# Two chained graph layers on one core: a row block's closing operations placed one by one, six units of work moved between sweeps

## The edit

Eight of the 14 extras stay in turn 7; the other six (row block 0, column blocks 4 to 6) become the first units of sweep 2, which grows from 58 to 64. The inverse square root of a row block's end is taken apart: `value`, `recip`, `square`, `fix`, `rstd` and `shift` have each a lag of their own. All lags are new; those of most steps of the last three row blocks are longer. The three layers and the merge of row block 7 follow TensorE's half units 4, 7, 10 and 13 of sweep 2 in place of 1, 2, 3 and 4. The low part's wait for the load goes (it waits for the high part, which waited for the load).

```diff
-EXTRA = {v: [(0, (v - 4) // UPC, v % UPC)] for v in range(4, UPB)}
-EXTRA[UPB - 1] += [(0, 6, 0), (0, 6, 1)]
-VISITS2 = [(1, range(1, 7)), (2, range(2, 4)), (0, range(7, 8)), ...
+EXTRA = {v: [(0, (v - 4) // UPC, v % UPC)] for v in range(4, 4 + 4 * UPC)}
+VISITS2 = [(0, range(4, 7)), (1, range(1, 7)), (2, range(2, 4)), (0, range(7, 8)), ...
-STEP_NAMES = ("aggregate", "out", "relu", "add", "stats", "moments", "sqrt", "root", "rstd", "norm")
+STEP_NAMES = ("aggregate", "out", "relu", "add", "stats", "moments", "value", "sqrt", "recip", "square", "fix", "rstd",
+              "shift", "norm")
 LAGS = [
-    (4, 4, 8, 10, 11, 12, 14, 15, 16, 18),
-    (4, 4, 8, 10, 11, 12, 14, 15, 16, 18),
-    (4, 4, 8, 10, 11, 12, 14, 15, 16, 18),
-    (4, 4, 8, 10, 11, 12, 14, 15, 16, 18),
-    (4, 4, 8, 10, 11, 12, 14, 15, 16, 18),
-    (4, 4, 7, 8, 9, 10, 11, 12, 12, 13),
-    (4, 4, 6, 7, 7, 8, 8, 8, 8, 9),
-    (1, 1, 3, 5, 6, 7, 8, 9, 10, 11),
+    (3, 2, 8, 9, 10, 11, 11, 13, 14, 14, 15, 17, 18, 20),
+    (4, 3, 9, 10, 11, 12, 13, 15, 15, 16, 18, 18, 19, 21),
+    (4, 3, 9, 10, 11, 12, 13, 15, 16, 17, 20, 20, 20, 24),
+    (4, 4, 8, 10, 11, 12, 15, 17, 18, 19, 20, 22, 22, 24),
+    (4, 4, 8, 12, 13, 14, 15, 16, 16, 17, 18, 18, 19, 21),
+    (4, 4, 8, 12, 13, 13, 18, 18, 19, 19, 19, 19, 19, 21),
+    (4, 4, 9, 11, 13, 14, 14, 15, 16, 16, 17, 17, 20, 20),
+    (1, 1, 6, 8, 12, 13, 13, 14, 15, 18, 18, 18, 21, 22),
 ]
-LAST_PE = {"degree": 0, "layer0": 1, "layer1": 2, "layer2": 3, "merge": 4}
+LAST_PE = {"degree": 0, "layer0": 4, "layer1": 7, "layer2": 10, "merge": 13}
 ...
             def low(n, to):
                 hi, lo, c = to
-                dve.wait_ge(s_raw[n % RAW_SLOTS], loads(n))
 ...
-            def invert(r, call, q=0):
-                base = call * ROOT_STEPS + 1
+            def reciprocal(r, call, q=0):
                 dve.wait_ge(s_sqrt[q], call + 1)
                 nc.vector.reciprocal(r, sroot[q]).then_inc(s_root[q], 1)
-                dve.wait_ge(s_root[q], base + 1)
+
+            def square(r, call, q=0):
+                dve.wait_ge(s_root[q], call * ROOT_STEPS + 2)
                 nc.vector.tensor_tensor(fix[q], r, r, ALU.mult).then_inc(s_root[q], 1)
 ...
-                    if at["root"] == m:
+                    if at["value"] == m:
+                        variance(s_ln2[q], base, q)
+                    if at["recip"] == m:
                         if p >= 2:
                             dve.wait_ge(s_fin, p - 1)
-                        invert(rstd[q][:, :], *end_root(p))
+                        reciprocal(rstd[q][:, :], call, q)
+                    if at["square"] == m:
+                        square(rstd[q][:, :], call, q)
+                    if at["fix"] == m:
+                        times_value(call, q)
                     if at["rstd"] == m:
-                        newton(rstd[q][:, :], s_ln2[q], *end_root(p))
+                        correct(rstd[q][:, :], s_ln2[q], call, q)
+                    if at["shift"] == m:
 ...
```

More of the change, by code:

```diff
@@ L30 @@
 TURN = [[(b, u) for b in [*range(g, NB), *range(g)] for u in range(UPC)] for g in range(NB)]
-EXTRA = {v: [(0, (v - 4) // UPC, v % UPC)] for v in range(4, UPB)}
-EXTRA[UPB - 1] += [(0, 6, 0), (0, 6, 1)]
-VISITS2 = [(1, range(1, 7)), (2, range(2, 4)), (0, range(7, 8)), (2, range(4, 7)), (1, range(7, 8)), (3, range(3, 5)),
+EXTRA = {v: [(0, (v - 4) // UPC, v % UPC)] for v in range(4, 4 + 4 * UPC)}
+VISITS2 = [(0, range(4, 7)), (1, range(1, 7)), (2, range(2, 4)), (0, range(7, 8)), (2, range(4, 7)), (1, range(7, 8)), (3, range(3, 5)),
            (7, range(7, 8)), (3, range(5, 6)), (2, range(7, 8)), (3, range(6, 8)), (5, range(5, 8)), (6, range(6, 8)),
@@ L69 @@
 STEPS2 = max(at["norm"] for at in STEP_AT) + 1
-assert all(STEP_AT[p]["rstd"] <= STEP_AT[p + 2]["add"] for p in range(NB - 2))
+assert all(STEP_AT[p]["shift"] <= STEP_AT[p + 2]["add"] for p in range(NB - 2))
 assert all(STEP_AT[p]["norm"] <= STEP_AT[p + 1]["norm"] for p in range(NB - 1))
@@ L508, in _, with times_value, correct, invert @@
             fix = [root[q][:, 2 * JT:3 * JT] for q in range(2)]
-            def invert(r, call, q=0):
-                base = call * ROOT_STEPS + 1
+            def reciprocal(r, call, q=0):
                 dve.wait_ge(s_sqrt[q], call + 1)
                 nc.vector.reciprocal(r, sroot[q]).then_inc(s_root[q], 1)
-                dve.wait_ge(s_root[q], base + 1)
+            def square(r, call, q=0):
+                dve.wait_ge(s_root[q], call * ROOT_STEPS + 2)
                 nc.vector.tensor_tensor(fix[q], r, r, ALU.mult).then_inc(s_root[q], 1)
-            def newton(r, done, call, q=0):
-                base = call * ROOT_STEPS + 1
-                dve.wait_ge(s_root[q], base + 2)
+            def times_value(call, q=0):
+                dve.wait_ge(s_root[q], call * ROOT_STEPS + 3)
                 nc.vector.scalar_tensor_tensor(out=fix[q], in0=fix[q], scalar=-0.5, in1=value[q],
                                                op0=ALU.mult, op1=ALU.mult).then_inc(s_root[q], 1)
-                dve.wait_ge(s_root[q], base + 3)
+            def correct(r, done, call, q=0):
+                dve.wait_ge(s_root[q], call * ROOT_STEPS + 4)
                 nc.vector.scalar_tensor_tensor(out=r, in0=fix[q], scalar=1.5, in1=r,
                                                op0=ALU.add, op1=ALU.mult).then_inc(done, 1)
+            def invert(r, call):
+                reciprocal(r, call)
+                square(r, call)
+            def newton(r, done, call):
+                times_value(call)
+                correct(r, done, call)
             def split_weights():
@@ L566, in moments, with variance @@
                 ins.then_inc(s, 1)
+            def variance(s, base, q=0):
                 dve.wait_ge(s, base + 3)
@@ L655, in _ @@
                         moments(s_ln, (g - 1) * LN_STEPS)
+                        variance(s_ln, (g - 1) * LN_STEPS)
                     if v == TURN_DVE["root"]:
@@ L695, in _ @@
                     moments(s_ln, h * LN_STEPS)
+                    variance(s_ln, h * LN_STEPS)
                 if m == LAST_DVE["invert"]:
@@ L720, in _ @@
                         moments(s_ln2[q], base, q)
-                    if at["root"] == m:
+                    if at["value"] == m:
+                        variance(s_ln2[q], base, q)
+                    call, _ = end_root(p)
+                    if at["recip"] == m:
                         if p >= 2:
                             dve.wait_ge(s_fin, p - 1)
-                        invert(rstd[q][:, :], *end_root(p))
+                        reciprocal(rstd[q][:, :], call, q)
[3 more added lines that the diff above has]
+                        times_value(call, q)
                     if at["rstd"] == m:
-                        newton(rstd[q][:, :], s_ln2[q], *end_root(p))
+                        correct(rstd[q][:, :], s_ln2[q], call, q)
+                    if at["shift"] == m:
                         dve.wait_ge(s_ln2[q], base + 4)
```

## The computation

```python
def conv(x, a, eps, W, b):              # three layers
    ax = a @ x
    h = ax + (1.0 + eps[0]) * ax
    for i in range(3):
        h = relu(h @ W[i].T + b[i])
    return h
out1, out2 = conv(x, adj, eps1, W1, b1), conv(x2, adj, eps2, W2, b2)
h = layernorm(x + concatenate((out1, out2), axis=1) @ Wm.T + bm)
d = sum(adj, axis=1) ** -0.5
y = relu((d[:, None] * adj * d[None, :]) @ h @ W)
return layernorm(h + y)
```

## Baseline

| | before |
|---|---|
| median time of three runs, us | 617.24 |
| profiled execution: own time, us | 617.92 |
| profiled execution: span, us | 616.1 |
| TensorE busy, us (share) | 594.9 (97%) |
| VectorE busy, us (share) | 500.8 (81%) |
| ScalarE busy, us (share) | 299.8 (49%) |
| mean DMA rate over the span | 182 GB/s |
| granted TensorE clock, mean | 0.995 |

### Profiler output for the unedited kernel

One profiled execution on the slowest core, in us unless ns is written; L12 is line 12 of the kernel. 1 busy time (PEld: TensorE's weight loads), 2 busy tenths in 40 slices (PEclk: granted clock), 3 DMA queues, 4 the chain that ended last, 5 costly groups with the idle time before them and its releaser, 6 DMA issues.

```text
span 616.1 us, 7584 instructions
## 1 busy us (share of the span) xinstructions
PE 594.9 (97%) x2704; PEld 487.5 (79%) x2704; DVE 500.8 (81%) x791; ACT 299.8 (49%) x409; POOL 4.7 (1%) x13
## 2 busy tenths in 40 slices
PE   8999999999999999999999999999999999999982
PEld 5787787888888888888888888888888877888761
DVE  5999999989798868786868586757667986779994
ACT  5644733643454255225522442225644557558874
POOL 0000000000000000000000000000000000000001
PEclk9999999999999999999999999999999999999997
DMA  8965764653455335433533253344475587789931
GB/s 315 336 222 196 223 219 136 194 168 118 137 187 166 125 109 193 142 106 113 189 108 123 92 194 103 103 137 136 143 245 197 200 289 230 266 264 339 323 134 68
DMA packets 32853, 112.30 MB, mean 182 GB/s; under 512 B 3952, under 2 KB 4592, under 8 KB 32816
## 3 DMA queue, kind: packets, MB, share of 16 engines
q1 hardware_dynamic: 31968, 109.73, 52.9%
q0 software_dynamic: 560, 1.84, 0.8%
q10 hardware_dynamic: 288, 0.26, 0.1%
HBM read 109.71 MB, written 2.10 MB: 181 GB/s over the span
## 4 chain that ended last, share of the span: by engine, by line
PE 72%; DVE 16%; issue 5%; DMA 3%; ACT 3%; SPq 1%; DVEq 0%; ACTq 0%
PE sum L738 16%; PE sum L739 16%; PE sum L740 16%; PE ah L738 5%; PE ah L739 5%; PE ah L740 5%; DVE a_lo L483 5%; DVE rowacc L500 3%; DVE x_lo L483 2%; DMA raw<-adj 2%; PE mix L772 2%; PE mlp L754 1%; PE mlp L753 1%; PE mlp L756 1%; DMA part<-x 1%
## 5 line engine op out<-in xcount | busy, mean ns | idle before, releaser
L343 ACT ACTIVATE a_hi<-raw 128x1024 fp32r<-128x1024 f32 x161 | 169.3, 1060 | 214.5 <-PE ah L740 149.5
L483 DVE TENSOR_TENSOR a_lo<-raw,a_hi 128x1024 fp32r<-128x1024 f32 x161 | 195.5, 1221 | 69.1 <-ACT a_hi L343 68.2
L738 PE MATMUL sum<-a_hi,x_hi 128*128 128x512 f32 x512 | 201.3, 393 | 3.2 <-DVE a_lo L483 3.2
L740 PE MATMUL sum<-a_hi,x_lo 128*128 128x512 f32 x512 | 199.4, 389 | 0.0
L739 PE MATMUL sum<-a_lo,x_hi 128*128 128x512 f32 x512 | 199.3, 389 | 0.0
L500 DVE TENSOR_TENSOR rowacc<-rowacc,raw 128x1024 f32<-128x1024 f32 x120 | 146.3, 1219 | 0.1
L738 PEld LDWEIGHTS sum<-a_hi,x_hi 128*128 128x128 f32 x512 | 96.2, 188 | 24.9 <-issue 3.6
L740 PEld LDWEIGHTS sum<-a_hi,x_lo 128*128 128x128 f32 x512 | 96.1, 188 | 20.3
L739 PEld LDWEIGHTS sum<-a_lo,x_hi 128*128 128x128 f32 x512 | 96.2, 188 | 19.6 <-issue 0.2
L738 PE MATMUL ah<-a_hi,hs_hi 128*128 128x512 f32 x132 | 51.6, 391 | 0.1
L483 DVE TENSOR_TENSOR x_lo<-raw,x_hi 128x1024 fp32r<-128x1024 f32 x38 | 45.4, 1219 | 7.7 <-ACT x_hi L343 7.7
(11 more groups left out here) (85 smaller groups left out, 512.1 us busy)
## 6 DMA issues: line engine op xcount, KB each, us to landing
raw<-adj SPq DMA_DIRECT2D x199, 512.0 KB, 3.4
res<-x SPq DMA_DIRECT2D x7, 256.0 KB, 5.4
part<-x SPq DMA_DIRECT2D x7, 256.0 KB, 6.1
out<-res POOLq DMA_DIRECT2D x7, 256.0 KB, 2.3
wts<-weights SPq DMA_DIRECT2D x1, 576.0 KB, 5.4
raw<-adj SPq DMA_DIRECT2D x2, 256.0 KB, 3.6
out<-res SPq DMA_DIRECT2D x1, 256.0 KB, 2.0
res<-x ACTq DMA_DIRECT2D x1, 128.0 KB, 3.4
```

The costliest lines, as they stand in the source:

```text
L343: nc.scalar.activation(hi[:, c], slot(n), ACT.Copy).then_inc(s_hi, 1)
L483: nc.vector.tensor_tensor(lo[:, c], slot(n), hi[:, c].bitcast(F32), ALU.subtract).then_inc(s_lo, 1)
L738: nc.tensor.matmul(acc[:, :], w_hi[:, wc], hi[:, ac], start=first, stop=False)
L740: return nc.tensor.matmul(acc[:, :], w_lo[:, wc], hi[:, ac], start=False, stop=last)
```

## On the chip

Run time went down by 0.97%.

| | before | after |
|---|---|---|
| median, us (four runs each) | 617.4 (616.35 to 617.75) | 611.24 (610.82 to 611.77) |
| ratio to before | | 0.9903, 95% interval 0.9886 to 0.9921 |
| profiled execution: own time, us | 617.92 | 611.77 |
| profiled execution: span, us | 616.1 | 609.9 |
| TensorE / VectorE / ScalarE busy, us | 594.9 / 500.8 / 299.8 | 593.6 / 498.6 / 300.8 |

The change made the kernel 6.2 us faster. No engine's busy time tells why: the three moved by 1.3, 2.2 and 1.0 us. The forecast was 614.4 us, range 612.0 to 617.4.

What follows compares the result with a forecast made beforehand. The prediction took TensorE to bound nearly all of the kernel, with late splits making it wait near the end of sweep 2. Its sum was 617.2 - 3.2 (waits) + 0.4 (tail) = 614.4 us, range 612.0 to 617.4.

Steps and rivals of the forecast that it cites:

- the mechanism: Late sweep 2: ends of row blocks 5, 6 and 3 delay VectorE's splits; the change pushes much of them behind the last split.
- the size of the waits: Before the last product of sweep 2: TensorE waits 2.1 + 2.1 = 4.2 us for late splits.
- how much of them goes: Late sweep 2: 3 of 4.2 us of waiting go; additions and statistics of row blocks 5 and 6 together 3.2 us.
- The pauses between dependent small operations: On VectorE: taking the 128x4 operations apart spares short pauses between dependent ones; no size given.
- The tail: After the last product: no net gain, perhaps half a microsecond lost, as pushed-back work meets the last block's chain; 0.4 us in the sum.
- The last addition and square root: Tail: block 6's additions and roots come before the last block's addition, two normalisations before its square root.
- The last relu: Tail: the last row block's relu goes ahead of the previous block's normalisation (1.63 us); a few tenths at most come back.
- The six units come out even: Sweep 2: the six moved units cost TensorE the same; their splits fall where VectorE was idle, so no net effect.
- The rival: Sweep 2: row block 7's later layers hold ScalarE and VectorE back, waits stay or grow; about 619 us; slower given 0.16.

## Afterwards

### Why the prediction was wrong: the mechanism held; the waits, and the new lags of five row blocks, were mis-sized

**The main cause.** In the last 50 us of sweep 2 VectorE, not TensorE, set the pace of the kernel before, and the new order of the row blocks' closing steps took enough work and idle time from between its late splits that TensorE no longer waits for them. The new lags and the separate 128x4 operations, put alone into the kernel before, took 611.14 us, against 611.24 us for the whole change and 617.4 us before. The six moved units and the spread layers of row block 7 add nothing. Nor does the dropped wait for the load show: two splits in a row start 1.14 us apart with it and without it.

In the kernel before, the last split started 60.2 us after the 33rd from the end (541.0 to 601.3 us); in the change it took 51.6 us (541.9 to 593.5 us). TensorE needs 49.0 us for those units when it doesn't wait. Between those splits VectorE now does two additions and two statistics of row blocks less. It stands there 0.8 us idle in place of 3.3 us. These two account for 5.6 of the 8.6 us; the rest is in aggregates and small operations, of which fewer stand there and fewer behind one that they need. The groups of VectorE in that stretch, before (windows 542 to 602 us):

```profile
L483 DVE TENSOR_TENSOR x_lo<-raw,x_hi 128x1024 fp32r<-128x1024 f32 x21 | 25.2, 1218 | 3.3 <-ACT x_hi L343 3.3
L558 DVE BATCH_NORM_STATS2 stats<-res 128x6 f32<-128x128 f32 x28 | 6.1, 281 | 0.1
L715 DVE TENSOR_TENSOR res<-rowacc,res 128x512 f32<-128x512 f32 x7 | 4.8, 685 | 0.0
```

and after (543 to 595 us):

```profile
L483 DVE TENSOR_TENSOR a_lo<-raw,a_hi 128x1024 fp32r<-128x1024 f32 x11 | 13.3, 1217 | 0.8 <-ACT a_hi L343 0.8
L568 DVE BATCH_NORM_STATS2 stats<-res 128x6 f32<-128x128 f32 x20 | 4.3, 281 | 0.0
L729 DVE TENSOR_TENSOR res<-rowacc,res 128x512 f32<-128x512 f32 x5 | 3.4, 685 | 0.0
```

**Step that failed: the size of the waits.** The prediction took TensorE's waits for late splits as the 4.2 us that the list of waits gives. They cost 6.4 us. The list counts idle time after a product's busy time has ended, and a product is shown busy for 0.39 us while the next one can start 0.227 us after it. One wait of the kernel before on TensorE (start us, us, and in brackets the idle time):

```profile
596.65 0.39 PE L739 MATMUL sum<-a_lo,hs_hi 128*128 128x512 f32 x1
596.88 0.39 PE L740 MATMUL sum<-a_hi,hs_lo 128*128 128x512 f32 x1
597.72 0.47 PE L738 MATMUL sum<-a_hi,hs_hi 128*128 128x512 f32 x1 [0.46 <-DVE a_lo L483]
598.03 0.40 PE L739 MATMUL sum<-a_lo,hs_hi 128*128 128x512 f32 x1
598.26 0.39 PE L740 MATMUL sum<-a_hi,hs_lo 128*128 128x512 f32 x1
```

The starts are 0.84 us apart (596.88 to 597.72) in place of 0.23, a loss of 0.61 us where 0.46 is shown; the next start comes after 0.31 us, 0.08 us more. Nine such places lie between 574 and 603 us, two of them so short (starts 0.27 and 0.44 us apart) that little or no idle time appears. Their starts are 7.70 us apart in sum; 9 x 0.227 = 2.04 us would be the stream's own, which leaves 5.7 us, and with 9 x 0.08 us behind them 6.4 us. A wait before row block 7's merge, 0.3 to 0.4 us and not shown as idle either, went as well. Together that is the 6.7 us that the stretch lost.

**Step that failed: how much of them goes.** The prediction let 3 of the 4.2 us go: 3.2 us in its sum, which are the additions and statistics of row blocks 5 and 6. The new lags of the other row blocks it put at nothing. All of the waits went. Pushing the late steps of the last three row blocks behind the last split, alone, took the stretch down by 2.8 us and the kernel to 614.85 us. So that term was about right, and what it gives alone is near the forecast of 614.4 us. But it removed only the last three of the nine waits; six stayed. The other 3.9 us of the stretch come from the new places of the other row blocks' steps. With all of the change kept but the small operations, which were put back together, the traced execution has no wait for a split and a stretch of 148.93 us, against 148.85 us in the change. One such place can be seen. VectorE's 3.3 us of idle time in the kernel before is a wait for ScalarE at 545 us. ScalarE had stood at row block 0's relu, whose product TensorE issued four units behind the row block's last unit; after the change it is two. Which of the other new places count was not tested. With the large steps of all row blocks near their old places and the rest of the change kept, the kernel took 618.62 us, no better than before.

The pauses between dependent small operations, which the prediction named without a size, are the smaller part as far as the traces go. With those operations together again, VectorE needs about 1.4 us more between the late splits, which its lead just covers, and the tail grows by 1.1 us. That kernel took 614.01 us in place of 611.24; its traced execution is the fastest (612.56 us), and where the others lose the rest stays open.

**The tail: right in size.** It was put at no gain or half a microsecond lost, 0.4 us in the sum; 0.60 us was measured (12.26 to 12.86 us from the last product's start). The aggregate starts 0.87 us sooner behind the last product, because root operations no longer stand before it, and 1.5 us are lost after it. The last addition and square root are issued behind steps of row blocks 5 and 6, as forecast. The last relu was forecast to come sooner by a few tenths. It does go ahead of the normalisations, but now stands behind row block 5's square root at 599.87 us, for which ScalarE stands 1.68 us idle, and starts 0.6 us behind the end of its product.

**The six units come out even: right, for an incomplete reason.** The prediction held that their splits fall where VectorE is idle. Beside the new lags and the spread layers they do come out even. Moved alone they cost 3.4 us (620.85 us), 3.1 of them in the stretch. Most of that is a new wait of 2.6 us: TensorE reaches the next of row block 7's layers while ScalarE is still making high parts. Idle time on VectorE was not enough to look at; the price was in a short chain between TensorE and ScalarE. Whether the new lags without the spread layers would do was not run.

**The rival** said that the spread layers would hold back the splits until their lead never recovers. The lead did fall: near 530 us the split of the unit that TensorE begins was finished 10.3 us earlier before the change, and 1.7 us after it. But it grew from there to 4 us and never fell below 0.8 us, where before it shrank to 0.2 us by 574 us. A lead that is large at the start of a sweep was worth nothing: before the change VectorE stood 4.3 us at row block 0's aggregate and ScalarE 9.6 us at its relu, both waiting for TensorE, and by 549 us the lead was 1.8 us:

```profile
537.00 0.69 DVE L674 COPY hid<-sum 128x512 f32<-128x512 f32 x1 [4.31 <-PE sum L740]
543.33 1.14 ACT L447 ACTIVATE rowacc<-sum,dinv 128x128 f32<-128x128 f32 x4 [9.55 <-PE sum L845]
```

### What to carry to other kernels

Where one engine feeds another, compare start to start of the fed engine's instructions with its undisturbed step, not the idle time shown, when busy times overlap: here 4.2 us shown were 6.4 us lost. In a static order, keep from between the last feeds everything that may wait until after them, and look at the earlier closing steps as well: the last three row blocks gave 2.8 us of the 6.7, the others the rest. Put unrelated work between dependent small operations where the feeding engine's lead is short. Before work is moved next to a chain that crosses engines, look at what that chain will wait for: here the move alone cost 3.4 us.

### What the runs showed of the hardware

Dependent operations of 128x4 on VectorE, each behind a semaphore of the one before, start 0.19 to 0.21 us apart, though each lasts 0.16 us. Unrelated ones start 0.07 to 0.10 us apart. Small operations after the change, unrelated ones between two splits and then dependent ones:

```profile
572.85 1.22 DVE L483 TENSOR_TENSOR x_lo<-raw,x_hi 128x1024 fp32r<-128x1024 f32 x1
573.98 0.16 DVE L750 SCALAR_TENSOR_TENSOR shift<-meanvar,rstd 128x4 f32<-128x4 f32 x1
574.05 0.16 DVE L580 TENSOR_SCALAR root<-meanvar 128x4 f32<-128x4 f32 x1
574.12 1.22 DVE L483 TENSOR_TENSOR x_lo<-raw,x_hi 128x1024 fp32r<-128x1024 f32 x1
...
605.26 0.16 DVE L520 SCALAR_TENSOR_TENSOR root<-root 128x4 f32<-128x4 f32 x1
605.46 0.16 DVE L525 SCALAR_TENSOR_TENSOR rstd<-root,rstd 128x4 f32<-128x4 f32 x1
605.65 0.16 DVE L750 SCALAR_TENSOR_TENSOR shift<-meanvar,rstd 128x4 f32<-128x4 f32 x1
```

The two unrelated small operations cost 0.14 us there in all. The Trainium skill, in "VectorE: DVE Perf Modes", section "The DRAIN you can't avoid", says that a semaphore after each of eight copies costs nothing extra: they took 13.88 us with it and without it. That does not carry over to operations this short, as far as the traces here show: one that waits for the operation just before it starts about 0.12 us later than an unrelated one. No run here has the same dependent operations without their semaphores.

The step of 0.227 us between products of 512 columns at a granted clock of 1.00 is 5% above the 216 ns that "TensorE: Matmul & The Clock Gate" of the Trainium skill, in its section "Back-to-back issue gap", gives as the gap of an isolated matmul of this width. The sustained 131 ns that the same section names appears nowhere in these traces.
